# Attention scores as plain fp32 matmuls on four row groups, with three pairs of score banks

### What does this kernel compute?

```python
B, Sq, D = 2, 512, 128      # queries; 77 keys, 16 heads of 8
q, k, v = proj(layernorm(x), Wq, bq), proj(ctx, Wk, bk), proj(ctx, Wv, bv)
scores = einsum('bhqd,bhkd->bhqk', q, k) / sqrt(8)
out = einsum('bhqk,bhkd->bhqd', sigmoid(scores), v)
x = x + out.reshape(B, Sq, D) @ Wo.T + bo

t = layernorm(x).reshape(-1, 128)
route_prob = softmax(t @ switch_w + switch_b)     # 8 experts
routes = argmax(route_prob)
out[routes == e] = gelu(t @ w1[e] + b1[e]) @ w2[e] + b2[e]    # F = 512
x = x + out * max(route_prob)
```

### What was edited?

Queries are kept in one fp32 tile `q_sb` and keys in one fp32 block matrix `kblk` without the group axis. A score matmul contracts 32 partitions, those of its group, in plain fp32. The four helper steps of the stacking (`sel`, `wkrep`, `split_high` and `split_low`, `stack_q` and `copy_stack`) are gone, and with them the banks that they used; these make a third pair of score banks. The attention of both batches now shares one bank. The first batch's transposes and query projection come in two halves, one for ScalarE and one for VectorE. The order of units, TensorE's order, and the order of VectorE's early work change as shown; the value bias is added before the mask instead of after it. `x1_part` and `one_hot`, which lay in the memory of the stacked queries, get tiles of their own.

```diff
+NP = 3
-        sel = sb("sel", [P, 2, G, 4, GD], F32R)
-        q_part = sb("q_part", [P, B, 2, S], F32R)
-        q_stack = sb("q_stack", [P, B, G, S], F32R)
-        kf = sb("kf", [P, G, B * SK])
-        kpart = sb("kpart", [P, G, B * SK], F32R)
-        kblk = sb("kblk", [P, B, G, KC], F32R)
+        q_sb = sb("q_sb", [P, B, S])
+        kblk = sb("kblk", [P, B, KC])
...
+        pair = [ctx.enter_context(nc.psum_tensor(f"pair{i}", [P, 2, 512], F32)) for i in range(NP)]
+        misc = ctx.enter_context(nc.psum_tensor("misc", [P, 512], F32))
+        att = ctx.enter_context(nc.psum_tensor("att", [P, 512], F32))
+        bank = [misc, pair[2][:, 1, :], att, pair[2][:, 0, :]]
+        k_ps, v_ps = pair[0][:, 0, 0:B * SK], pair[2]
+        xT_ps = [misc[:, 0:half_s], att[:, 0:half_s], misc[:]]
+        q_ps = [pair[1][:, 0, 0:half_s], pair[1][:, 1, 0:half_s], misc[:]]
...
-        units = [(0, t, pr) for pr in range(2) for t in range(KT)] + [(1, t, pr) for t in range(KT) for pr in range(2)]
+        units = [(b, t, pr) for b in range(B) for t in range(KT) for pr in range(2)]
...
# VectorE
+            def mask_keys(b):
+                v.scalar_tensor_tensor(
+                    kblk[:, b, 0:HG * SK].rearrange("p (h k) -> p h k", h=HG),
+                    k_ps[:, b * SK:(b + 1) * SK].unsqueeze(1).to_broadcast([P, HG, SK]), w1st[:, KB:KB + 1],
+                    w1st[:, KMASK:KMASK + HG].unsqueeze(2).to_broadcast([P, HG, SK]), ALU.add, ALU.mult
+                ).then_inc(kblk_ok, 1)
...
+            need(stats_first(range(0, CB)))
+            moments_first(0)
+            dve.wait_ge(k_ok, 1)
+            mask_keys(0)
+            mask_keys(1)
+            stats_first(range(CB, CB + 2))
             normalise_first(0)
+            dve.wait_ge(xT_ok, 2)
+            v.tensor_copy(xnT[:, 0, half_s:S], xT_ps[1]).then_inc(xT_copied[1], 1)
+            need(stats_first(range(CB + 2, C)))
+            moments_first(1)
+            dve.wait_ge(q_ok, 2)
+            v.tensor_scalar(q_sb[:, 0, half_s:S], q_ps[1], w1st[:, QB:QB + 1], None, ALU.add).then_inc(q_sb_ok[0], 1)
...
# ScalarE
             act.wait_ge(xT_ok, 1)
-            a.copy(xnT[:, 0, :], xT_ps[0][:]).then_inc(xT_copied, 1)
-            split_high(0)
-            copy_stack(ACT_STACKS[0])
+            a.copy(xnT[:, 0, 0:half_s], xT_ps[0]).then_inc(xT_copied[0], 1)
+            act.wait_ge(q_ok, 1)
+            a.activation(q_sb[:, 0, 0:half_s], q_ps[0], ACT.Identity, bias=w1st[:, QB:QB + 1]).then_inc(q_sb_ok[0], 1)
             for n in range(len(units)):
                 sigmoid(n)
-                if n == 0:
-                    copy_stack(ACT_STACKS[1])
-                if n == 2:
-                    split_high(1)
...
# TensorE
             def score(n):
...
-                if n >= 2:
-                    pe.wait_ge(prob_ok, n - 1)
+                if n >= NP:
+                    pe.wait_ge(prob_ok, n - NP + 1)
                 for j in range(2):
-                    g = 2 * pr + j
-                    all_stacked(b * G + g)
-                    ins = mm(pair[n % 2][0:KR, j, :], kblk[:, b, g, t * KR:(t + 1) * KR], q_stack[:, b, g, :],
-                             start=True, stop=True)
+                    gs = slice((2 * pr + j) * GD, (2 * pr + j + 1) * GD)
+                    ins = mm(pair[n % NP][0:KR, j, :], kblk[gs, b, t * KR:(t + 1) * KR], q_sb[gs, b, :], start=True, stop=True)
                 ins.then_inc(score_ok, 1)
...
+            keep_warm(pair[0][:, 1, :], 2)
+            transpose_x(0, range(0, CB // 2), xT_ps[0])
+            transpose_x(0, range(CB // 2, CB), xT_ps[1])
             project_q(0)
-            keep_warm(bank[1][:], 5)
-            stack_q(0)
-            stack_q(1)
+            keep_warm(pair[0][:, 1, :], 1)
+            project_q(1)
+            keep_warm(pair[0][:, 1, :], 2)
             score(0)
-            stack_q(2)
             score(1)
-            transpose_x(1)
-            stack_q(3)
             score(2)
-            project_q(1)
+            pe.wait_ge(xT_copied[0], 1)
+            transpose_x(1, every, xT_ps[2])
             score(3)
             score(4)
-            stack_q(4)
+            project_q(2)
+            attend(0, 0)
             score(5)
-            stack_q(5)
-            attend(0, 0)
             score(6)
-            stack_q(6)
-            stack_q(7)
             attend(0, 1)
             score(7)
+            score(8)
             attend(0, 2)
-            score(8)
             score(9)
+            score(10)
             project_out(0, every)
-            score(10)
+            attend(1, 0)
             score(11)
             transpose_x1(0, every)
-            attend(1, 0)
+            attend(1, 1)
             router(0, every)
-            attend(1, 1)
             attend(1, 2)
             rank(0)
```

More of the change, by code:

```diff
@@ L48 @@
 LEAD = 3
-KW, KB, QB, IDENT = 0, D, D + G, D + G + 1
+KW, KB, QB, IDENT = 0, D, D + 1, D + 2
 KMASK = IDENT + P
-KSIGN = KMASK + HG
-CTX = KSIGN + 1
+CTX = KMASK + HG
 NFIRST = CTX + B * SK
@@ L75, in first_constants @@
     p = np.arange(P)
-    t = np.zeros((P, P + HG + 1), np.float32)
+    t = np.zeros((P, P + HG), np.float32)
     t[:, 0:P] = np.eye(P)
@@ L79, in first_constants @@
         t[:, P + h] = (p % GD) // DH == h
-    t[:, P + HG] = -((p // GD) % 2)
     return t
@@ L134, in build_program @@
         xnT = sb("xnT", [P, B, S])
-        q_part = sb("q_part", [P, B, 2, S], F32R)
-        q_stack = sb("q_stack", [P, B, G, S], F32R)
-        kf = sb("kf", [P, G, B * SK])
-        kpart = sb("kpart", [P, G, B * SK], F32R)
-        kblk = sb("kblk", [P, B, G, KC], F32R)
+        q_sb = sb("q_sb", [P, B, S])
+        kblk = sb("kblk", [P, B, KC])
+        x1_part = sb("x1_part", [P, 2, S], F32R)
+        one_hot = sb("one_hot", [P, C, S], F32R)
         vtmp = sb("vtmp", [KR, B, KT * P])
@@ L182, in build_program @@
         hT = shared[:, NT * (ROW + 3 * D + P):NT * (ROW + 3 * D + P) + 3 * F].rearrange("p (i n) -> p i n", i=3)
-        x1n, x1_part = xn, q_part[:, 0]
-        one_hot = q_stack[:].rearrange("p b g s -> p (b g) s")
+        x1n = xn
         w_sb = sb("w_sb", [P, NT, WCOLS])
         b2_sb = sb("b2_sb", [P, NT, D])
[L190 to L200, removed]
+        pair = [ctx.enter_context(nc.psum_tensor(f"pair{i}", [P, 2, 512], F32)) for i in range(NP)]
[3 more added lines that the diff above has]
+        k_ps, v_ps = pair[0][:, 0, 0:B * SK], pair[2]
+        half_s = S // 2
+        xT_ps = [misc[:, 0:half_s], att[:, 0:half_s], misc[:]]
+        q_ps = [pair[1][:, 0, 0:half_s], pair[1][:, 1, 0:half_s], misc[:]]
+        y_ps = [[misc[:, c * D:(c + 1) * D] for c in range(CB)],
                 [t[:, 0:D] for t in (bank[3], bank[1], pair[0][:, 0, :], pair[0][:, 1, :])]]
-        x1T_ps = [[bank[3][:, c * P:(c + 1) * P] for c in range(CB)],
+        x1T_ps = [[misc[:, c * P:(c + 1) * P] for c in range(CB)],
                   [t[:, 0:P] for t in (pair[1][:, 0, :], pair[1][:, 1, :], bank[3], bank[1])]]
-        logit_ps = [bank[1], bank[2]]
+        logit_ps = [misc, att]
         rank_bank = [bank[0], pair[0][:, 0, :]]
@@ L207, in build_program @@
         count_ps = [t[:, CB * E:CB * E + E] for t in rank_bank]
-        mean_ps = pair[1][:, 1, KT * P:KT * P + E]
+        mean_ps = pair[2][:, 1, KT * P:KT * P + E]
         h_ps = [pair[1][:, 0, :], pair[1][:, 1, :]]
@@ L227, in build_program @@
         pool_step, dve_step = sem("pool_step"), sem("dve_step")
[L228 to L234, removed]
+        half_ok, heat_ok, ones_ok, tok_ok = sem("half_ok"), sem("heat_ok"), sem("ones_ok"), sem("tok_ok")
+        ctxrep_ok, tri_ok, rw_ok = sem("ctxrep_ok"), sem("tri_ok"), sem("rw_ok")
+        aggr_ok, rstd_ok, xn_ok, xT_ok = sem("aggr_ok"), sem("rstd_ok"), sem("xn_ok"), sem("xT_ok")
+        xT_copied = [sem(f"xT_copied{i}") for i in range(3)]
         xb_ok = sem("xb_ok")
[L236 to L239, removed]
+        k_ok, kblk_ok, v_ok, v_read, vblk_ok = (sem("k_ok"), sem("kblk_ok"), sem("v_ok"), sem("v_read"),
+                                                sem("vblk_ok"))
+        q_ok, q_sb_ok = sem("q_ok"), [sem(f"q_sb_ok{b}") for b in range(B)]
         score_ok, prob_ok, att_ok, att_copied = sem("score_ok"), sem("prob_ok"), sem("att_ok"), sem("att_copied")
@@ L249, in build_program @@
             sem("f_read"), sem("o_ok"))
-        units = [(0, t, pr) for pr in range(2) for t in range(KT)] + [(1, t, pr) for t in range(KT) for pr in range(2)]
-        ATT_AFTER = {(b, t): 1 + max(n for n, u in enumerate(units) if u[:2] == (b, t)) for b in range(B) for t in range(KT)}
-        ACT_STACKS = (0, 2)
+        units = [(b, t, pr) for b in range(B) for t in range(KT) for pr in range(2)]
         BY_PE = (2, 3)
         srow_parts = [(DIRECT, DIRECT + LEAD), (0, DIRECT), (DIRECT + LEAD, NT)]
-        def pieces_done(b):
-            return sum(len(pieces) for pieces in q_pieces[0:b + 1])
         def x1_written(engine, n):
@@ L312, in _ @@
```

(149 more changed lines are left out.)

27 lines of the change are left out of this document (4 added, 23 removed).

### What does the profiler show before the change?

One profiled execution on the slowest core, in us unless ns is written; L12 is line 12 of the kernel. 1 busy time (PEld: TensorE's weight loads), 2 busy tenths in 40 slices (PEclk: granted clock), 3 DMA queues, 4 the chain that ended last, 5 costly groups with the idle time before them and its releaser, 6 DMA issues.

```text
span 86.9 us, 1606 instructions
## 1 busy us (share of the span) xinstructions
PE 71.1 (82%) x477; PEld 51.7 (60%) x478; DVE 52.7 (61%) x209; ACT 43.7 (50%) x112; POOL 37.2 (43%) x55
## 2 busy tenths in 40 slices
PE   3995953899699999999857989949999999999000
PEld 1383813475333364576242569949999999999000
DVE  0079998779855259599899951146666755354200
ACT  4440320398944497047689039554655566665000
POOL 7418930047000005303878774001787644556430
PEclk9999999569999999999999999999999999999975
DMA  2999999999500000000011111399999998411100
GB/s 23 273 295 288 178 309 420 415 409 409 236 0 0 8 4 0 0 0 0 0 42 62 51 43 62 75 253 289 271 251 232 353 390 251 151 35 38 30 26 0
DMA packets 9529, 13.40 MB, mean 154 GB/s; under 512 B 937, under 2 KB 7212, under 8 KB 9520
## 3 DMA queue, kind: packets, MB, share of 16 engines
q1 hardware_dynamic: 8640, 12.01, 44.3%
q0 software_dynamic: 736, 1.07, 3.8%
q10 hardware_dynamic: 144, 0.22, 1.3%
HBM read 11.21 MB, written 2.54 MB: 158 GB/s over the span
## 4 chain that ended last, share of the span: by engine, by line
PE 46%; issue 14%; DVE 14%; POOL 12%; DMA 6%; ACT 3%; POOLq 0%; SPq 0%
PE bank L1091 12%; PE pair L1082 11%; PE bank L890 7%; PE pair L878 6%; POOL slots_dram L357 5%; PE bank L860 4%; DMA shared<-slots_dram 3%; DVE kpart L426 3%; DMA slots_dram<-rows,slot 3%; DVE kblk L437 2%; ACT shared L765 2%; DVE q_part L404 2%; PE bank L1068 2%; POOL result L363 1%; DVE xn L388 1%
## 5 line engine op out<-in xcount | busy, mean ns | idle before, releaser
L821 ACT ACTIVATE shared<-pair,w_sb 128x128 f32<-128x128 f32 x60 | 17.0, 370 | 11.5 <-PE pair L1082 11.5
L363 POOL DMA_INDIRECT result<-shared x15 | 14.6, 971 | 15.7 <-DVE shared L716 14.2
L1082 PE MATMUL pair<-shared,w_sb 128*128 128x128 f32 x120 | 15.8, 276 | 0.4 <-ACT shared L813 0.4
L1091 PE MATMUL bank<-w_sb,shared 128*128 128x128 f32 x120 | 15.7, 275 | 0.0
L1082 PEld LDWEIGHTS pair<-shared,w_sb 128*128 128x128 f32 x120 | 14.5, 192 | 0.8 <-ACT shared L813 0.8
L765 ACT ACTIVATE shared<-pair 103x1024 f32<-103x1024 f32 x12 | 11.9, 1022 | 5.7 <-PE pair L878 5.7
L1091 PEld LDWEIGHTS bank<-w_sb,shared 128*128 128x128 f32 x120 | 14.5, 192 | 0.0
L709 DVE TENSOR_TENSOR shared<-bank,b_sb 128x128 f32<-128x128 f32 x15 | 4.4, 291 | 13.0 <-PE bank L1091 13.0
L878 PE MATMUL pair<-q_stack,kblk 128*103 128x512 f32 x24 | 9.2, 477 | 0.5 <-ACT q_stack L760 0.3
L357 POOL DMA_INDIRECT slots_dram<-rows,slot x8 | 8.2, 1019 | 2.3 <-issue 2.3
L346 POOL TENSOR_SCALAR var_eps<-rows 128x2 f32<-128x2 f32 x4 | 0.9, 223 | 17.1 <-DVE rows L484 17.1
(11 more groups left out here) (154 smaller groups left out, 109.3 us busy)
## 6 DMA issues: line engine op xcount, KB each, us to landing
w_sb<-weights SPq DMA_DIRECT2D x4, 1028.0 KB, 11.8
w_sb<-weights SPq DMA_DIRECT2D x7, 514.0 KB, 6.5
slots_dram<-blank SPq DMA_DIRECT2D x1, 990.0 KB, 9.9
shared<-slots_dram SPq DMA_DIRECT2D x1, 528.0 KB, 5.2
x_sb<-tokens SPq DMA_DIRECT2D x2, 256.0 KB, 4.1
b_sb<-b SPq DMA_DIRECT2D x1, 512.0 KB, 14.8
b_sb<-b SPq DMA_DIRECT2D x7, 64.0 KB, 8.2
shared<-slots_dram SPq DMA_DIRECT2D x1, 264.0 KB, 3.1
```

The lines of the kernel that those rows point to most:

```text
L363: gp.indirect_dma_start(out, bass.IndirectOffsetOnAxis(ap=srow[:, i, TOK:TOK + 1].bitcast(I32), axis=0), o_sb[:, i, :], None, bounds_check ...
L821: a.activation(hT[:, i % 3, k * P:(k + 1) * P], h_ps[i % 2][:, k * P:(k + 1) * P], ACT.Gelu_apprx_tanh, bias=w_sb[:, i, WB + k:WB + k + 1] ...
L1082: ins = mm(h_ps[i % 2][:, k * P:(k + 1) * P], w_sb[:, i, W1 + k * P:W1 + (k + 1) * P], sxnT[:, i, :], start=True, stop=True)
L1091: ins = mm(f_ps[i % 2][:, 0:D], hT[:, i % 3, k * P:(k + 1) * P], w_sb[:, i, W2 + k * D:W2 + (k + 1) * D], start=(k == 0), stop=(k == FC - 1))
```

### How fast was the old version?

| | before |
|---|---|
| median of 3 runs | 89.81 us (88.87 to 90.19) |
| the span of the profiled execution | 86.9 us |
| TensorE matmul busy | 71.1 us (82%), 477 instructions |
| VectorE busy | 52.7 us (61%), 209 instructions |
| ScalarE busy | 43.7 us (50%), 112 instructions |
| GpSimd busy | 37.2 us (43%), 55 instructions |

### Did it help?

Faster: a run takes 8.7% less time than it did.

The kernel after takes 81.88 us against 89.75 us, a ratio of 0.9132 with the 95% interval 0.9072 to 0.9192. The profiled executions have spans of 79.9 and 86.9 us, and the ranking of the first batch comes at 30.46 us where the earlier trace rows has 37.50; behind it both kernels need the same 49.4 us (86.9 - 37.50 and 79.9 - 30.46). So all of the difference in the profiled executions arises ahead of the ranking.

The account below looks back on a forecast made before the run. The prediction saw one chain up to the first batch's ranking: first score 4.9 us earlier, ranking near 30.5 instead of 37.50. Of those 7 us it took 6.2: 89.8 - 6.2 = 83.6 us, 81.8 to 87.0 in 8 of 10 cases.

Parts of the forecast that it names:

- an earlier first score is passed on in full to the ranking and the end: Up to the first batch's ranking: one chain, first score 4.9 us earlier; everything later should only shift.
- four row groups work at once: Score matmuls on TensorE: if row groups share like column groups, a two-matmul unit costs 1.0 us, two adjacent units 1.0 together.
- sharing inside a unit only: Rival on the scores: only a unit's two matmuls overlap, 12 us instead of 7, about 86.8 us; no separate chance.
- 98 us for none: Rival on the scores: row groups never overlap, 25 us instead of 7, ranking 8 us late; no separate chance.
- two neighbouring units share a slot: Scores on TensorE: two adjacent units cost 1.0 us together, giving 7 such slots.
- The times of the steps: Batch 0: first score at 11.0 us, last attention ending near 21 to 22, ranking near 30.5.
- the second stretch: First score to ranking: 7 score slots, 6 attends of 1.0, about 4 us other work, 17 in all, plus some 2 waits.
- the deduction: On the whole gain: 6.2 us taken, since tile shape changes and partly missed overlap eat some of the 7.
- the 2.45 us cast: Before the first score: the cast of the keys, counted among the rounding, splitting and stacking that the change removes.

### Why was the prediction right, and where its sum was off?

**Main cause.** The kernel went from 89.75 to 81.88 us, and the traces show 7.04 us of it: the first score starts 4.52 us earlier (11.40 instead of 15.92 us), and the stretch from there to the ranking of the first batch's tokens is 2.52 us shorter (19.06 instead of 21.58 us). Behind the ranking both kernels take 49.4 us. The new scores can be plain fp32 without a loss because four matmuls of 32 rows share TensorE: two neighbouring units of two score matmuls each took 1.12 us.

**That an earlier first score is passed on in full to the ranking and the end: right.** With the old key preparation put back into the new kernel as work that nobody reads, the first score and the ranking both came 1.39 us later, and the span grew by 1.5 us.

**That four row groups work at once: right, and the condition for everything.** The prediction took this over from the attention matmuls on four column groups, which shared 0.99 us; that row groups share in the same way was an assumption. With all scores on two row groups, two neighbouring units took 1.97 us, the ranking came 2.93 us later, and the kernel took 85.28 us. With all scores on one row group it took 118.43 us. The alternatives in the prediction, 86.8 us for sharing inside a unit only and 98 us for none, were in the right order; the second was far too low, since the granted clock fell to 0.50 (1.2 GHz) from 17 to 48 us, and a score matmul then took 1.79 us instead of 0.95. The Trainium skill, page "TensorE: Matmul & The Clock Gate", section "Part 3: Packing small matmuls — row/col tiling", states that matmuls on different row groups overlap, with a measured speedup of 3.07 for four tiles of 32 rows and 512 columns. This kernel agrees in kind and shows more: 4 x 0.95 us one after another against 1.12 us together, 3.4.

**That two neighbouring units share a slot: right; the third pair of score banks keeps the unit behind them from waiting.** With two pairs in turn the first two units still took 1.12 us together, but the third waited 1.19 us for the first sigmoid, and the kernel took 84.73 us.

**The times of the steps: right to half a microsecond.** First score forecast at 11.0, measured 11.40 us; last attention of batch 0 forecast at 21 to 22, measured 21.96; ranking forecast near 30.5, measured 30.46.

**How the second stretch added up: two errors that cancel, which is luck.** The forecast had 17 us of TensorE work from first score to ranking and 2 us of waits on sigmoids, 19 in all; measured were 19.06. But TensorE was at work for 18.35 us of them: the seven slots of scores (a slot is one unit or two neighbouring ones) took 8.0 us and not 7, the six attentions 6.0 as forecast, and transposes, projections and router 4.4 instead of 4. Most slots took 1.04 to 1.05 us, but the one at 14.09 us took 1.55: its second unit started only at 14.53, when the sigmoid that read its banks was over (13.46 + 1.02). So of the 2 us of waits on sigmoids some 0.5 came, inside a slot, and otherwise TensorE worked without a gap until it waited 0.71 us for VectorE's choice of expert. The forecast of the ranking also doesn't follow from the terms beside it: the last attention of batch 0 at 21 to 22 us and the ranking 7.65 us behind it give 28.7 to 29.7 us and not 30.5. The distance was in fact 8.50 us (21.96 to 30.46).

**The step that was mis-sized: the deduction.** The forecast had 7 us in its timeline and then took only 6.2 as the gain, for changes of tile shape and missed overlap. A missed overlap did occur, the 0.5 us just named, but inside the 7: the ranking came 7.04 us earlier. A price for changes of tile shape shows nowhere: units and attention matmuls follow each other without a gap (1.12 us at 21.88, and the next work at 22.93). Without the deduction the forecast is 89.8 - 7.0 = 82.8 us, nearer to 81.88. The remaining 0.9 us is the start of the sum: 89.8 was the median of three spread executions, while the one whose trace gave all the terms had a span of 86.9 us, which went with measured times near 88.8.

**The step whose reason was wrong: the 2.45 us cast.** The prediction counted it as a cost of rounding the keys. The same cast takes 0.48 us when GpSimd is idle. In the kernel before it ran beside two GpSimd operations (9.42 to 11.64 us) and ended at 11.98. With GpSimd held until the cast was over, the masks behind it took 2.63 us instead of 0.67 and the time stayed; with GpSimd held until the masks were over too, the old kernel took 86.66 instead of 88.99 us. So of the 7.04 us by which the ranking moved, 2.23 could be had in the old kernel without new scores (37.50 to 35.27: about 1.8 of stall and 0.4 of clock), 2.70 are what else the change did ahead of the first score (14.10 to 11.40), and 2.11 are the shorter stretch behind it (21.17 to 19.06). No run takes the 2.70 apart into the steps left out, the projection in two halves and the earlier masks, nor the 2.11 into fewer matmuls and the new order. The total came out well because both causes of the slow cast vanish together, which the prediction did not foresee: the change removes the cast, and also GpSimd's work from that place. The bias product is gone, and the first residual addition now waits until both batches are normalised and starts at 13.42 instead of 10.37 us.

**What the shorter stretch could still have given.** The time from first score to last attention shrank by 3.2 us (21.6 to 18.35), the stretch to the ranking by only 2.5: the ranking now waits 0.71 us for VectorE's choice of expert. In the kernel before, two attentions (1.92 us) stood between router and ranking and covered that choice; now it is one (1.06 us). Whether another order wins the 0.7 us was not tried.

**TensorE's clock: a small share.** The kernel before showed a granted clock of 0.85 from 14.4 to 25.6 us, after a wait of 2.35 us; the new one shows 1.00 from 11 to 22 us. Filling that wait with matmuls on a constant tile restored 1.00 and gave 0.5 us (ratio 0.9935, 0.9905 to 0.9964).

### What carries over to other kernels?

Where a matmul contracts only 32 rows, place its operands on their own 32 partitions and put four such matmuls, on four row groups, next to each other in the order, each with a free PSUM bank: here that made four fp32 matmuls nearly as cheap as one (1.12 against 0.95 us), and it needed bank pairs enough for two neighbouring units plus the one that is being read. Before a slow operation is counted as the price of what it computes, compare it with the same shape elsewhere and look at what GpSimd does beside it; one added wait was worth 2.3 us here. The wait had to go past the masks as well as the cast, or the stall only moved to the next operation on the path.

### What did the hardware show that was not expected?

- A VectorE copy or multiply by a scalar, fp32 from SBUF to SBUF, stalls beside GpSimd's work on 384 or 512 columns until that is done: the cast of 128 x 616 took 2.44 us instead of 0.48, and one mask of 128 x 308 took 2.33 us instead of 0.37. GpSimd's index fill, which reads no tensor, did it too: with GpSimd held past the masks, a mask of the second batch that started at 18.18 us beside it (18.12 to 18.68) took 0.68 us. Beside GpSimd's power of four columns (8.02 to 9.18 us, kernel before) the normalisation showed no stall, 1.12 us against 1.11 later.
- A VectorE multiply of two SBUF tensors (103 x 384) meets the same stall, and the engine that starts first goes on. With the scores on two row groups the multiply started during GpSimd's addition (14.36 to 15.62 us) and took 1.08 us instead of 0.55. In the kernel after it started 0.10 us ahead of the addition and took 0.55, and the addition took 1.59 us instead of 1.26:

```profile
14.95 1.08 DVE L393 TENSOR_TENSOR vblk<-vtmp,cst 103x384 f32<-103x384 f32 x1
14.36 1.26 POOL L314 TENSOR_TENSOR x_sb<-x_sb,brow 128x512 f32<-128x512 f32 x1
...
14.73 0.55 DVE L393 TENSOR_TENSOR vblk<-vtmp,cst 103x384 f32<-103x384 f32 x1
14.83 1.59 POOL L314 TENSOR_TENSOR x_sb<-x_sb,brow 128x512 f32<-128x512 f32 x1
```

- The Trainium skill, page "GPSIMD Engine Reference", section "1. Specifications", says that the SBUF interfaces are shared with VectorE, with contention for VectorE instructions in a two-port mode or with two SBUF inputs. The traces agree with both halves, by the 2.44 and the 1.08 us above. The Trainium skill, page "VectorE: DVE Perf Modes", section "The perf-mode tier table (the rule you actually need)", puts the fp32 copy from SBUF in the double-rate mode; the trace agrees, 0.48 us for the copy against 0.86 for the multiply-add of the same 128 x 616.
- TensorE's granted clock fell to 0.50 while TensorE was busy without a gap, mostly with scores on one group of 32 rows (17 to 48 us, kernel of 118.43 us). In the profiled executions with the scores on two and on four row groups in three pairs of banks it was 1.00 from 11 to 22 us. The Trainium skill, page "TensorE: Matmul & The Clock Gate", section "What's actually happening", calls 1.2 GHz the idle state and 2.4 GHz the busy one; here a fully busy TensorE had the lower clock, and the measurement decides. Why it does so was not tried.
